# Two softmax attentions of a four-layer vision tower, worked by pairs of images on two partition halves instead of by groups of three images

## What was changed

Each step takes a pair of images, eight pairs in all: image 0 of the pair at partitions 0 to 37, image 1 at partitions 64 to 101. Scores are 38x38 for each image and head, so no key of another image is ever computed, and the second layer needs no mask; its maximum and subtraction read PSUM directly. Probabilities of two heads lie side by side, 64 apart, and are turned together in one transpose of 102 rows by 102 columns of result; what comes out has the keys of the even head at partitions 0 to 37, of the odd head at 64 to 101. The values are therefore computed per image into both halves (even heads below, odd heads above), and a product takes one quadrant: keys of one half, queries of one half. The exponential and the copy out of PSUM are two instructions a pair. The constant matmuls inside the loop are left out, and those ahead of it are fewer. The norm and the turn of the second layer's outputs take eight tiles instead of six. The core of the diff:

```diff
+        PAIRS, PT2 = IMAGES // 2, 2 * SEQ
+        ROWS2 = 64 + SEQ
+
+        def pair_tok(p):
+            return slice(p * PT2, (p + 1) * PT2)
+
+        def image_rows(s):
+            return slice(64 * s, 64 * s + SEQ)
...
+        OP = RO[:, :, :, :].rearrange("p a g n -> p (a g n)")[:, 0:PAIRS * D].rearrange("p (g n) -> p g n", g=PAIRS)
+        PARTS = 2
+
+        def scores_of(p, heads):
+            o = p % 3 * 16 * 64
+            return arena2[0:ROWS2, o:o + heads * 64].rearrange("p (h n) -> p h n", n=64)
+
+        def key_scores(p, heads):
+            return scores_of(p, heads)[:, :, 0:SEQ]
+
+        def best_of(p, heads):
+            return r_mx[0:ROWS2, p % 3, 0:heads]
+
+        def turned_p(p, heads):
+            o = 2 * C * SLOTS + p % 2 * 8 * PT2
+            return arena[:, o:o + heads // 2 * PT2].rearrange("p (t i n) -> p t i n", i=2, n=SEQ)
+
+        def values_of(p, each, hd):
+            o, n = 2 * C * SLOTS + 2 * 8 * PT2, 2 * each * (hd + 1)
+            return arena[:, o + p * n:o + (p + 1) * n].rearrange("p (i m d) -> p i m d", i=2, d=hd + 1)
+
+        def v_tensor(pe, s, layer, hd):
+            w = a_w(layer, 2).rearrange("p k (m a d) -> p k m a d", a=2, d=hd)
+            for p in range(PAIRS):
+                if p >= 2:
+                    pe.wait_ge(sem(s + "v_out"), p - 1)
+                for i in range(2):
+                    at = (2 * p + i) * SEQ
+                    for k in range(C):
+                        for a in range(2):
+                            last = pe.matmul(bank[6 + p % 2][image_rows(a), i * P:(i + 1) * P], XT[:, k, at:at + SEQ],
+                                             w[:, k, :, a, :], start=(k == 0), stop=(k == C - 1))
+                last.then_inc(sem(s + "v"), 1)
...
+        def v_vector(v, s, each, hd):
+            for p in range(PAIRS):
+                v.wait_ge(sem(s + "v"), p + 1)
+                v.tensor_copy(values_of(p, each, hd)[0:ROWS2, :, :, 0:hd],
+                              bank[6 + p % 2][0:ROWS2, 0:2 * P].rearrange("p (i m d) -> p i m d", i=2, d=hd))\
+                    .then_inc(sem(s + "v_out"), 1)
+
+        def v_ones(v, s, each, hd):
+            for p in range(PAIRS):
+                last = v.memset(values_of(p, each, hd)[0:ROWS2, :, :, hd], 1.0)
+            last.then_inc(sem(s + "v_ones"), 1)
+
+        def unused_rows(v, s, heads, hd):
+
+            v.wait_ge(sem(s + "v_out"), PAIRS)
+            v.memset(banks[32:64, 6:8, 0:heads // 2 * (hd + 1)], 1.0).then_inc(sem(s + "v_ones"), 1)
...
+            n = heads // 8
             for j in (0, 4, 1, 5, 2, 6, 3, 7):
-                c, at = j // 4, slice(j % 4 * 32, j % 4 * 32 + 32)
-                n = heads // 8
-                keys = KM[at, c, :, tok(g)] if n == 2 else KT[at, c, tok(g)]
-
-                last = pe.matmul(bank[j % 4][0:toks, c * n * toks:(c + 1) * n * toks], QT[at, c, tok(g)], keys,
-                                 start=True, stop=True)
+                for i in range(2):
+                    c, at = j // 4, slice(j % 4 * 32, j % 4 * 32 + 32)
+                    t = slice((2 * p + i) * SEQ, (2 * p + i + 1) * SEQ)
+                    keys = KM[at, c, :, t] if n == 2 else KT[at, c, t]
+                    last = pe.matmul(bank[j % 4][image_rows(i), c * n * SEQ:(c + 1) * n * SEQ], QT[at, c, t], keys,
+                                     start=True, stop=True)
             last.then_inc(sem("score"), 1)
...
+        def score_vector(v, s, p, heads):
+            S, mx = key_scores(p, heads), best_of(p, heads)
+            v.wait_ge(*nth(s, "score", p + 1))
+            if p >= 3:
+                v.wait_ge(*nth(s, "pT", (p - 2) * PARTS))
+            src = banks[0:ROWS2, 0:4, 0:heads // 4 * SEQ].rearrange("p r (c n) -> p r c n", n=SEQ)
+            if heads == 16:
+                v.tensor_tensor(S.rearrange("p (r c) n -> p r c n", r=4), src,
+                                causal[0:ROWS2, :].unsqueeze(1).unsqueeze(1).to_broadcast([ROWS2, 4, 4, SEQ]), ALU.add)\
+                    .then_inc(sem("masked"), 1)
+                v.wait_ge(*nth(s, "masked", p + 1))
+                vchain.link(v, v.tensor_reduce(mx, S, AX, ALU.max))
+                v.tensor_tensor(S, S, mx.unsqueeze(2).to_broadcast([ROWS2, heads, SEQ]), ALU.subtract)\
+                    .then_inc(sem("shifted"), 1)
+            else:
+                vchain.link(v, v.tensor_reduce(mx.rearrange("p (r c) -> p r c", r=4), src, AX, ALU.max))
+                v.tensor_tensor(S.rearrange("p (c r) n -> p r c n", r=4), src,
+                                mx.rearrange("p (r c) -> p r c", r=4).unsqueeze(3).to_broadcast([ROWS2, 4, 2, SEQ]),
+                                ALU.subtract).then_inc(sem("shifted"), 1)
...
+        def turn_p_tensor(pe, s, p, heads, j):
+            n, done = heads // 2 // PARTS, p * PARTS + j
+            S = scores_of(p, heads).rearrange("p (t a) n -> p t (a n)", a=2)
+            pe.wait_ge(*nth(s, "exp", done + 1))
+            if p:
+                pe.wait_ge(*nth(s, "pT_out", done - 1))
+            for t in range(n):
+                last = pe.transpose(bank[4 + j][:, t * P:t * P + ROWS2], S[:, j * n + t, :], ident[0:ROWS2, 0:ROWS2])
...
+            pe.wait_ge(*nth(s, "pT_out", p * PARTS + j + 1))
+            for t in range(j * n, (j + 1) * n):
+                m, value = (4 * (t % 2) + t // 2,) * 2 if heads == 16 else (t, t % 2)
+                for a in range(2):
+                    for i in range(2):
+                        last = pe.matmul(bank[6 + a][image_rows(i), m * (hd + 1):(m + 1) * (hd + 1)],
+                                         PT[image_rows(a), t, i, :], VP[image_rows(a), i, value, :], start=True, stop=True)
+            if j == PARTS - 1:
                 last.then_inc(sem("pv"), 1)
 
-        def softmax_tensor(pe, s, heads, hd, shared):
+        def softmax_tensor(pe, s, heads, hd):
 
             score_tensor(pe, s, 0, heads)
-            pe.wait_ge(sem(s + "v_out"), G)
-            keep_busy(pe, 7, 10)
+            pe.wait_ge(sem(s + "v_out"), PAIRS)
+            keep_busy(pe, 5, heads // 2)
             score_tensor(pe, s, 1, heads)
-            keep_busy(pe, 7, 14)
-            for j in range(heads // 4):
+            keep_busy(pe, 5, heads // 2)
+            for j in range(PARTS):
                 turn_p_tensor(pe, s, 0, heads, j)
-                keep_busy(pe, 7, 2)
-            for g in range(G):
-                if g + 2 < G:
-                    score_tensor(pe, s, g + 2, heads)
-                for j in range(heads // 4):
-                    if g + 1 < G:
-                        turn_p_tensor(pe, s, g + 1, heads, j)
-                    pv_tensor(pe, s, g, heads, hd, shared, j)
-                    keep_busy(pe, 7, 2)
-
-        def out_vector(v, s, g, heads, hd):
-            toks = width(g)
-            o = bank[6][0:toks, 0:heads * (hd + 1)].rearrange("p (h d) -> p h d", h=heads)
-            den = r_mx[0:toks, 3, 0:heads]
-            v.wait_ge(*nth(s, "pv", g + 1))
-            if g:
-                v.wait_ge(*nth(s, "o", g))
-            vchain.link(v, v.reciprocal(den, o[:, :, hd]))
-            v.tensor_tensor(O[0:toks, g, :].rearrange("p (h d) -> p h d", h=heads), o[:, :, 0:hd],
-                            den.unsqueeze(2).to_broadcast([toks, heads, hd]), ALU.mult).then_inc(sem("o"), 1)
-
-
-
-        PAIRS, PT2 = IMAGES // 2, 2 * SEQ
+            for p in range(PAIRS):
+                if p + 2 < PAIRS:
+                    score_tensor(pe, s, p + 2, heads)
+                for j in range(PARTS):
+                    if p + 1 < PAIRS:
+                        turn_p_tensor(pe, s, p + 1, heads, j)
+                    pv_tensor(pe, s, p, heads, hd, j)
...
+        def out_vector(v, s, p, heads, hd):
+            m = heads // 2
+            o = banks[0:ROWS2, 6:8, 0:m * (hd + 1)].rearrange("p a (m d) -> p a m d", d=hd + 1)
+            den = r_mx[0:ROWS2, 3, 0:heads].rearrange("p (a m) -> p a m", a=2)
+            v.wait_ge(*nth(s, "pv", p + 1))
+            if p:
+                v.wait_ge(*nth(s, "o", p))
+            vchain.link(v, v.reciprocal(den, o[:, :, :, hd]))
+            v.tensor_tensor(OP[0:ROWS2, p, :].rearrange("p (m a d) -> p a m d", a=2, d=hd), o[:, :, :, 0:hd],
+                            den.unsqueeze(3).to_broadcast([ROWS2, 2, m, hd]), ALU.mult).then_inc(sem("o"), 1)
...
-                    q = (i - g * PER) * SEQ
+                for i in range(2):
                     for lo, hi in ((0, 32), (32, SEQ)):
-                        sp.dma_start(by_head[i].rearrange("h q d -> q h d")[lo:hi],
-                                     O[q + lo:q + hi, g, :].rearrange("p (h d) -> p h d", h=16))\
+                        sp.dma_start(by_head[2 * g + i].rearrange("h q d -> q h d")[lo:hi],
+                                     OP[64 * i + lo:64 * i + hi, g, :].rearrange("p (h d) -> p h d", h=16))\
...
-            softmax_tensor(pe, s, 8, 32, 4)
-            keep_busy(pe, 7, 15)
```

(169 more changed lines are left out.)

48 lines of the change are left out of this document (10 added, 38 removed).

## The program it belongs to

```python
def second_layer_attention(x):            # heads 8, HD 32
    q, k, v = heads(x @ Wq + bq), heads(x @ Wk + bk), heads(x @ Wv + bv)
    attn = softmax(einsum('bhqd,bhkd->bhqk', q, k) / sqrt(32), axis=-1)
    v1 = concatenate([v[:, :4], v[:, :4]], axis=1)
    v2 = concatenate([v[:, 4:], v[:, 4:]], axis=1)
    out = einsum('bhqk,bhkd->bhqd', attn, v1) - lam * einsum('bhqk,bhkd->bhqd', attn, v2)
    out = rows(out)                       # (b, s, 256)
    return 0.2 * (norm(out) * ln_w + ln_b) @ Wo + bo

def fourth_layer_attention(x):            # heads 16, HD 16
    q, k, v = heads(x @ Wq), heads(x @ Wk), heads(x @ Wv)
    scores = einsum('bhqd,bhkd->bhqk', q, k) * 0.25
    scores = where(key_index > query_index, -1e6, scores)
    out = einsum('bhqk,bhkd->bhqd', softmax(scores, axis=-1), v)
    return out.reshape(b, s, 256) @ Wo + bo   # (b, h, s, d) read as rows of 256
```

## The kernel as it stood

| | |
|---|---|
| median of three runs | 1025.89 us (1023.47 to 1026.69) |
| the profiled execution | 1019.7 us, span 1017.7 us |
| busy in the span: PE, DVE, ACT, POOL | 956.6, 504.9, 454.7, 79.6 us |
| chain that ended last: PE, DVE, ACT, DMA | 77%, 14%, 3%, 2% |
| second layer's attention, first score to last output | 383.7 to 414.7 us |
| fourth layer's attention, first score to last output | 849.2 to 908.1 us |
| reciprocal and division of a group, fourth layer (L563, L564) | 0.25 and 0.42 us |
| constant matmuls (L301), whole program | 500, 134.4 us of PE |

### Its profile

One profiled execution on the slowest core, in us unless ns is written; L12 is line 12 of the kernel. 1 busy time (PEld: TensorE's weight loads), 2 busy tenths in 40 slices (PEclk: granted clock), 3 DMA queues, 4 the chain that ended last, 5 costly groups with the idle time before them and its releaser, 6 DMA issues.

```text
span 1017.7 us, 20092 instructions
## 1 busy us (share of the span) xinstructions
PE 956.6 (94%) x8084; PEld 814.4 (80%) x8084; DVE 504.9 (50%) x1264; ACT 454.7 (45%) x991; POOL 79.6 (8%) x120
## 2 busy tenths in 40 slices
PE   8888699999999989999999999999889989998997
PEld 6577496799999856599999999957689965855886
DVE  2489555211111138555555554547679856806212
ACT  0399472111111223467777666731256634512331
POOL 5200100223222110000000000010000010000000
PEclk9979999999999999999999999998899999969999
DMA  8000400688898400502222210000202000132572
GB/s 310 4 3 5 197 38 26 243 320 310 322 323 307 114 25 1 207 1 84 83 85 83 82 60 25 1 1 14 113 32 101 19 1 1 23 81 113 178 263 82
DMA packets 30587, 108.87 MB, mean 107 GB/s; under 512 B 12618, under 2 KB 19816, under 8 KB 24412
## 3 DMA queue, kind: packets, MB, share of 16 engines
q1 hardware_dynamic: 27240, 103.24, 28.0%
q0 software_dynamic: 3264, 4.46, 2.1%
HBM read 101.88 MB, written 5.80 MB: 106 GB/s over the span
## 4 chain that ended last, share of the span: by engine, by line
PE 77%; DVE 14%; issue 3%; ACT 3%; DMA 2%; POOL 0%; DVEq 0%; SPq 0%; ACTq 0%
PE banks L857 13%; PE banks L843 12%; PE banks L1504 10%; PE banks L1516 5%; PE banks L1055 4%; PE banks L301 4%; PE banks L350 3%; PE banks L1739 3%; PE banks L1753 3%; PE banks L1072 2%; PE banks L532 2%; DVE hT L662 2%; PE banks L405 2%; PE banks L737 1%; PE banks L1856 1%
## 5 line engine op out<-in xcount | busy, mean ns | idle before, releaser
L857 PE MATMUL banks<-parts 128*128 128x256 f32 (+1 forms) x1080 | 140.3, 282 | 0.0
L301 PE MATMUL banks<-busy_x,busy_w 128*128 128x512 bf16 x500 | 134.4, 400 | 0.1
L843 PE MATMUL banks<-parts 128*128 128x304 f32 x864 | 133.8, 304 | 0.8 <-DVE parts L336 0.7
L857 PEld LDWEIGHTS banks<-parts 128*128 128x128 f32 (+1 forms) x1080 | 132.7, 184 | 1.2 <-DVE parts L948 0.7
L843 PEld LDWEIGHTS banks<-parts 128*128 128x128 f32 x864 | 124.0, 190 | 1.7 <-issue 1.2
L1504 PE MATMUL banks<-RO,arena 128*128 128x128 f32 x952 | 111.5, 275 | 0.0
L948 DVE TENSOR_TENSOR parts<-feat,parts 128x304 fp32r<-128x304 f32 x144 | 67.8, 474 | 86.5 <-ACT parts L905 86.5
L1504 PEld LDWEIGHTS banks<-RO,arena 128*128 128x128 f32 x952 | 110.1, 192 | 0.8
L1582 DVE TENSOR_TENSOR hT<-banks,RO 128x512 f32<-128x512 f32 (+1 forms) x34 | 21.2, 624 | 142.7 <-ACT RO L1550 142.7
L904 ACT ACTIVATE feat<-banks,arena 128x304 f32<-128x304 f32 x144 | 74.0, 514 | 35.0 <-PE banks L843 34.9
L301 PEld LDWEIGHTS banks<-busy_x,busy_w 128*128 128x128 bf16 x500 | 49.7, 107 | 44.8 <-issue 6.6
(11 more groups left out here) (297 smaller groups left out, 1477.9 us busy)
## 6 DMA issues: line engine op xcount, KB each, us to landing
arena<-ffn_dram SPq DMA_DIRECT2D x17, 1792.0 KB, 7.4
arena<-ffn_dram SPq DMA_DIRECT2D x8, 2052.0 KB, 8.7
arena<-ffn_dram SPq DMA_DIRECT2D x17, 896.0 KB
arena<-ffn_dram SPq DMA_DIRECT2D x8, 1028.0 KB, 5.3
arena<-ffn_dram SPq DMA_DIRECT2D x8, 1024.0 KB, 5.3
arena<-ffn_dram SPq DMA_DIRECT2D x8, 770.0 KB, 4.4
wA<-attn_dram SPq DMA_DIRECT2D x4, 1024.0 KB, 8.6
arena<-patches_dram SPq DMA_DIRECT2D x6, 432.0 KB, 6.2
```

The lines of the kernel that those rows point to most:

```text
L301: pe.matmul(bank[b][:, :], busy_w[:, :], busy_x[:, :], start=True, stop=True)
L843: last = pe.matmul(bank[2 * (k % 2) + half][:, 0:HT], w[:, k % 2, c, :], xx[:, c, x], start=(c == 0 and n == 0), stop=(c == C - 1 and n == 2))
L857: last = pe.matmul(y_bank(g), hid[:, k % 2, tile(g)], w[:, k % 2, :], start=(f == 0 and g % 2 == 0 and p == 0), stop=(f == nf - 1 and p == 2),
```

## Expected

The prediction took VectorE, in lockstep with TensorE, to bound both attention loops. 20 us less in the fourth layer and 4 us less in the second, with about 2 us given back three times, made 18 us less: 1008 us, 993 to 1024.

## Measured

Run time went down by 3.1%.

The changed kernel takes 993.16 us (median; 987.85 to 995.95) against 1024.68 us for the kernel before, measured beside it in four runs, a ratio of 0.969 (0.964 to 0.975): about 31.5 us less. The profiled execution took 993.06 us, its span is 26.4 us shorter than that of before.

| stretch | before, us | after, us | change |
|---|---|---|---|
| start to first value matmul, second layer (not touched) | 378.0 | 380.8 | +2.8 |
| values, second layer | 5.7 | 7.4 | +1.7 |
| **loop, second layer** (first score to end of last division) | 30.9 | 21.6 | **-9.3** |
| last division to first matmul of the feed-forward part | 18.7 | 20.5 | +1.8 |
| from there to the fourth layer's values (not touched) | 410.4 | 410.5 | 0 |

A forecast was written before the change was run, and what follows sets the result against it.

The forecast's parts named there:

- VectorE sets the pace, in lockstep with TensorE: Second and fourth layers' attention loops: VectorE's score passes set the period, 4.23 and 7.34 us a group of three images.
- the period of a pair: Attention loops: 4 us a pair in the fourth layer (20 us less), 2.8 us in the second (4 us less).
- About half of the gain from the slow tail: Fourth layer's attention: about half of the 20 us gain comes from its last 14 us, run at granted clock 0.50.
- The strongest counter-argument: Both loops: without constant matmuls the clock stays at 0.50, costing some 25 us, 1045 us in all; slower given 0.12.
- What was given back: Around the loops: narrower value matmuls cost about 2 us in each layer, two more norm and turn tiles about 2 us.

## Looking back

### Why the prediction was right, and where its steps were wrong

The forecast was 1008 us with a range of 993 to 1024; 993.16 us came out. It lies in the range by 0.16 us, far less than the 8 us between the fastest and the slowest of the four runs, so that the hit is luck. The direction held, and the mechanism in part; the size was too small.

**The main cause.** Working by pairs shortened the work of both engines. For a group of three images in the fourth layer each had needed 7.0 to 7.3 us, 2.4 us an image; a pair of the changed kernel recurs every 3.0 us at full clock and every 3.8 us at half, 1.5 and 1.9 us an image. Neither engine alone would have done it: with VectorE's passes cut to a third in the old kernel the period stayed at 7.34 us, and with the constant matmuls taken out of the old loops TensorE waited for VectorE, the clock fell to 0.50 and the kernel got 1.2% slower. Both together took 15.3 us off the two loops, the full change 35.3 us. The other 20 us are known by subtraction only: they come with the small matmuls and with fewer constant matmuls ahead of the loops. Two further runs bear on them. With the products ordered one quadrant after another, 16 products of 38 by 38 took 0.98 us instead of 0.48 us and the loops were 13.4 us longer; with VectorE's maximum taken three times, so that its work for an image was that of the old kernel, the loops were 15 us longer.

**"VectorE sets the pace, in lockstep with TensorE" was half wrong.** VectorE was busy for 7.0 of 7.34 us and looked like the limit, but TensorE's own queue, constants included, took the whole 7.34 us: with VectorE's work cut to 3.2 us a group the period did not move. The forecast came out on the right side because the change shortens both.

**The mis-sized term was the period of a pair.** The forecast took 2.4 us for TensorE's 56 matmuls and added 1.6 us of waits, 4 us in all for the fourth layer; for the second it put 2.8 us. The matmuls at full clock were right: 0.54 us of scores, two parts of 0.57 us of turning and two of 0.48 us of products make 2.64 us. The waits were not: TensorE waited 0.4 to 0.6 us a pair at full clock, where VectorE's passes set 3.0 us, and hardly at all later, as matmuls of other pairs fill the time. At half the clock the matmuls themselves took 3.8 us, so that the 4 us were near for most of the loop, for another reason. From the third scores to the end, a pair took 3.4 us on average in the fourth layer and 2.2 us in the second (1.75 us at full clock, 2.4 us at half). The loops lost 35.3 us where 24 us were forecast.

**"About half of the gain from the slow tail" held as a share, though the clock did not recover.** The last 13 us of the old fourth-layer loop ran at a granted clock of 0.50. The stretch from the last subtraction to the last division fell from 19.9 to 6.7 us, 13.2 of the 26.0 us that this loop lost. But less work did it, not the clock: 18 us and more of the new loop ran at 0.50, its end included, and most of the second layer's too, which had been at full clock.

**The strongest counter-argument named a thing that happened, at a wrong price.** It held that the clock would stay at 0.50 through both loops without the constant matmuls, and it did through most of them. What the forecast set against it, that the first layer runs its pairs at 1.00, did not carry over. The counter-argument priced periods of 7.5 and 5.5 us; they were 3.8 and 2.4 us. (Its total of 1045 us does not follow from it either: 25 us on top of 1026 us are 1051 us, and the 6 us forecast as given back would come on top.) The small matmuls took about 1.5 times as long at half the clock (products 0.48 to 0.73 us, scores 0.54 to 0.81 us, turning 0.57 to 0.94 us), not twice, and VectorE and ScalarE, with slack by then, kept their times (0.79 us for a maximum, 0.42 us for a copy). With a constant matmul put ahead of each turned part the clock stayed at 1.00, and the loops were only 4.0 us shorter.

**What was given back was sized rightly**: 1.7 us more for the values in each layer (2 forecast), 1.8 us for the norm and the turn of eight tiles instead of six (2 forecast).

### What to carry to other kernels

When two engines are both busy for nearly the whole period, no share of busy time tells which one limits; add up each engine's queue for one period, filler matmuls included, and expect little from shortening one of them alone (here 4 of 90 us). When products are small enough for quadrants, issue neighbours on different quadrants: the order alone was worth a factor of two here. Price a fallen clock from rows of the same shape at both clocks, since the small matmuls here lost about a third of their speed at half the clock, not half.

### What the runs showed of the hardware

- The granted clock stayed at 0.50, which is 1.2 of 2.4 GHz, while the records show TensorE busy nearly without a break: 48.75 of 50 us with the old 114-row matmuls and no constants, 16.96 of 18 us with the pairs, where it had also been busy for 9.92 of 11 us before it fell. With a 512-column constant matmul ahead of each turned part it held 1.00 at 23.49 of 27 us. The old matmuls without constants held it for a while when VectorE's passes were short (11.88 of 12 us at 1.00). So stretches with much the same busy share in the records stand at either level here. The Trainium skill, "TensorE: Matmul & The Clock Gate", Part 1, says that activity releases the gate and that it knows two levels; the two levels are what these windows show, and what counts as activity is not settled by these runs.
- At 0.50, products with 114 by 114 weights took 1.8 times as long (those of a part 0.88 to 1.59 us), those of 38 by 38 only 1.5 times (0.48 to 0.73 us).
- Sixteen float32 products of 38 by 38 took 0.98 us with four in a row on each quadrant and 0.48 us with neighbours on different quadrants: a factor of two, by order of issue alone. The Trainium skill, "TensorEngine Tiling (Array Packing)", Key Properties, says that different tiles can load weights and multiply in parallel; the trace agrees, by that factor of two. Its Theoretical Speedup table gives up to twofold for one small dimension of at most 64; for two such dimensions that makes fourfold, an estimate from the page, and the factor here is half of it.
